# Spreading the fp4 quantization of the weights over the attention steps of the first stage, and moving the gate products and the next batch's norm with it

## The chip, the cores and the metric

The kernel runs on all 8 cores of one Trainium2 chip. Each core computes two of the 16 batches with its own copy of the weights, and no core waits for another. The metric is the device time of the slowest core, in microseconds (us). Lower is better.

## The reference, cut to what matters

For every batch (512 tokens of 128 features) two blocks follow one another:

```python
xn = layernorm(x)
x1 = x + attention(xn) + ffn_fp4(xn)             # block 0
xn2 = layernorm(x1)
out = x1 + mamba(xn2) + experts(xn2)             # block 1

# attention: 8 query heads, one shared key and value projection
logits = Q_h K^T;  O_h = softmax(logits) V;  Y = sum_h O_h proj_o[h]
# ffn_fp4: every operand is quantized blockwise to fp4 and back (16 values share a scale)
scale = max(|block|) / 6;  q = GRID[searchsorted(MID, |v / scale|)] * sign(v) * scale
gate = q(xn) q(w_gate)^T;  up = q(xn) q(w_up)^T
h = silu(gate) * up;  y = q(h) q(w_down)^T
```

The code takes xn for both uses, the attention and the gated network of block 0. Block 1 (a selective scan over 16 states, and 8 experts of which each token uses two) is not touched by the change.

## The kernel before, in words

The order of work is written out by hand. Each core goes through three stages: `one_a` (block 0 of the first batch), `both` (block 0 of the second batch woven into block 1 of the first) and `one_b` (block 1 of the second batch). Every engine walks the same list of `(kind, n)` entries and issues only its own part of each. Within an engine the order is strict: an instruction that waits holds back all that stand behind it. Between engines only semaphores order the work.

The change lies in `one_a`. Its backbone is 38 attention steps, of which the first 32 each bring a tile of 128 query tokens of one head (8 heads x 4 tiles). In step s:

- TensorE makes the scores of tile s (`a1`, three matmuls in `split_product`, L1058 to L1060) into one of two score banks. In every fourth step it also makes the queries of the next head (`queries`) into one of two further banks, TP[0] and TP[1], which the transposes use too. Then it transposes the probabilities of tile s-3 (`turn`, L1066) into the next TP bank, and multiplies transposed probabilities of the head before with the values (L1143).
- VectorE takes the row maximum of the scores (`neg_max`, L1511) and the reciprocal of the row sums of tile s-1 (`rsum`, L1516). In every fourth step it makes the low part of the next queries (`low`, L1477, tile `GT_lo`), and that instruction frees the TP bank.
- ScalarE copies the transposed probabilities out of their bank (`PT`, L784), takes the exponential of tile s-1 (L832), which frees a score bank, and multiplies the odd tiles by `rsum` (L841).
- GpSimd, called POOL in the profile, multiplies the even tiles by `rsum` (`divide`, L659).

Between the steps stands everything else that the first batch needs, by the tables at the top of the file. `FIRST_AFTER[s]` names what follows step s:

- `w_fp4_*` quantizes all weights of the fp4 network at once in the tile `hb`, 128 x 1120 values, on VectorE: six parts j = 0 to 5, where part 0 finds the scales (L1403 to L1406), part 1 divides by them (L1408), part 2 finds each value's exponent in two instructions (L1410, L1411), parts 3 and 4 round by adding and subtracting (L1413, L1415) and part 5 multiplies the scales back (L1417). It then releases `wq_ready`. `W_FP4` says which parts go together.
- `w_turn`: TensorE transposes the quantized weights in three groups, all through one bank (YB), so each group waits until ScalarE has copied the one before into `guT` and `wdT` (L753).
- `a_fp4a` to `a_fp4d` quantize xn into `xq` (tile u): parts 0 and 2 on VectorE, the others on POOL. `a_turn_q` transposes it to `xqT`, and ScalarE copies `xin` to `xres`.
- `w_half*` halves `W1T`; `(VALUES + GATES)[s]` places one value product (`VO`) after each of the steps 0 to 7 and one gate or up product (L1105) after each of the steps 8 to 15. The gate products write their result over `hb`.

`HID_FP4_AT[0]` = (18, 21) puts the quantization of the hidden values (128 x 1408) on VectorE behind steps 18 and 21; POOL does the division in step 18 and the rounding in steps 21, 23 and 25. It ends with `hq_ready`, for which TensorE waits at `HQ_AT` = 29 before it transposes the hidden values (L1124). `NORM_AFTER` puts the norm of the second batch into the same steps: statistics (`a_stats`), normalization (`a_norm`, L1450) and the four parts of its quantization. The square root between the first two is a POOL instruction (L624), which stands in POOL's queue behind the `divide` of that step.

## Time and profile before

| | us |
|---|---|
| Median of 3 runs | 444.57 |
| Lowest, highest | 442.72, 450.24 |
| Profiled execution, whole | 444.62 |
| Its span on the slowest core (core 2) | 442.8 |
| Spans of the eight cores | 437.2 to 442.8 |
| `one_a` on core 2, from its first matmul to the copy of its result | 10.3 to 127.7 |
| TensorE busy over the span | 333.4 (75%) |
| VectorE busy over the span | 357.7 (81%) |
| ScalarE, POOL busy | 218.6 (49%), 175.8 (40%) |

The span runs from the first instruction to the last on a core. The remaining 1.8 us of the execution lie outside it. A busy share over the whole span says little here, since the three stages have different limits. A row of a timeline gives the start, the duration, the engine, the line, the operation and in brackets the idle time before it with what ended it. The records of consecutive instructions of an engine overlap by up to 0.15 us, so the distance between two starts is the price of an instruction, rather than its duration.

### The profile page before, as it was taken

Reading aid. Unit: us, or ns where it says so; the run is one execution under the profiler, and the core shown is the slowest. Engines: PE = TensorE matmul, PEld = TensorE weight load, DVE = VectorE, ACT = ScalarE, POOL = GpSimd, SP = SyncE. Lnnn points to the kernel's source line nnn. Section 1 sums busy time; section 2 is a strip of 40 time slices with the busy share of each in tenths; the row PEclk is TensorE's granted clock in tenths of the full one; section 3 lists DMA queues with packets and bytes.
Section 4 is the critical chain, followed back from the end, with each engine's and each line's share of the span. In section 5 each row is a group of like instructions: output and inputs, shape, how many; then the busy total and the mean of one; then the engine's idle time right before and its main releaser. Section 6 shows DMA issues by size and latency. Waiting matters only on the chain.

```text
span 442.8 us, 3817 instructions; the slowest of 8 cores (437.2 to 442.8 us)
## 1 busy us (share of the span) xinstructions
PE 333.4 (75%) x1131; PEld 186.8 (42%) x1131; DVE 357.7 (81%) x537; ACT 218.6 (49%) x402; POOL 175.8 (40%) x131
## 2 busy tenths in 40 slices
PE   0885899959979969797988879824258737778776
PEld 0654666636637544454644444302223212233234
DVE  2399255894246686989998999999898799999996
ACT  1355767646716668675666567321015533333330
POOL 2025212575502004373231231342340867777771
PEclk9998999997998998988999999868569969999999
DMA  7900000000000000342415458442005576434200
GB/s 208 301 7 2 24 0 1 0 0 2 0 0 3 0 0 6 69 147 47 73 53 113 71 60 106 81 87 47 0 0 104 139 193 138 121 96 119 73 1 24
DMA packets 14661, 27.88 MB, mean 63 GB/s; under 512 B 1824, under 2 KB 3168, under 8 KB 14256
## 3 DMA queue, kind: packets, MB, share of 16 engines
q1 hardware_dynamic: 13584, 26.96, 27.1%
q10 hardware_dynamic: 1056, 0.67, 0.5%
q8 instruction: 9, 0.15, 0.1%
q14 instruction: 12, 0.10, 0.1%
HBM read 26.94 MB, written 0.69 MB: 62 GB/s over the span
## 4 chain that ended last, share of the span: by engine, by line
DVE 38%; PE 29%; issue 18%; ACT 6%; POOL 6%; DMA 2%; DVEq 0%; SPq 0%; POOLq 0%; ACTq 0%
DVE hst L1704 9%; PE bank L1143 8%; PE bank L1066 4%; DVE hst L1715 4%; POOL xs L671 4%; PE bank L1058 3%; PE bank L1060 3%; PE bank L1059 3%; DVE xs L1696 2%; DVE neg_max L1511 2%; DMA VO<-in_attn_o 2%; DVE m_g L1661 2%; PE bank L1105 2%; DVE hst L1565 1%; DVE xn L1450 1%
## 5 line engine op out<-in xcount | busy, mean ns | idle before, releaser
L671 POOL TENSOR_TENSOR xs<-xs,hst 128x512 f32<-128x512 f32 x32 | 41.7, 1303 | 105.1 <-DVE hst L1715 105.1
L1143 PE MATMUL bank<-PT,VO 128*128 128x512 f32 x128 | 67.9, 621 | 2.6 <-ACT PT L784 2.6
L1511 DVE TENSOR_REDUCE neg_max<-bank 128x1 f32<-128x512 f32 x64 | 43.7, 684 | 23.1 <-PE bank L1060 22.5
L832 ACT ACTIVATE Pb<-bank,neg_max 128x512 f32<-128x512 f32 x64 | 44.1, 689 | 32.8 <-DVE neg_max L1511 32.6
L659 POOL TENSOR_TENSOR Pb<-Pb,rsum 128x512 f32<-128x512 f32 x22 | 25.8, 1172 | 85.7 <-DVE rsum L1516 85.7
L1066 PE MATMUL bank<-ident,Pb 128*128 128x128 f32 x256 | 40.7, 284 | 16.1 <-DVE GT_lo L1477 15.5
L1058 PE MATMUL bank<-xnT_hi,GT_hi 128*128 128x512 f32 x64 | 47.0, 735 | 4.5 <-ACT Pb L832 2.9
L1066 PEld LDWEIGHTS bank<-ident,Pb 128*128 128x128 f32 x256 | 32.9, 147 | 34.2 <-issue 27.8
L784 ACT ACTIVATE PT<-bank 128x512 f32<-128x512 f32 x64 | 38.0, 594 | 10.4 <-PE bank L1066 10.0
L1704 DVE TENSOR_TENSOR_SCAN hst<-dA,dBx 128x1024 f32<-128x1024 f32 x16 | 41.2, 2574 | 0.3 <-ACT dA L920 0.3
L1704 DVE TENSOR_TENSOR_SCAN hst<-bank,dBx 128x1024 f32<-128x1024 f32 x16 | 36.4, 2277 | 0.0
L1715 DVE TENSOR_TENSOR hst<-hst,BCs 128x1024 f32<-128x1024 f32 x26 | 32.4, 1246 | 0.4
L841 ACT ACTIVATE Pb<-Pb,rsum 128x512 f32<-128x512 f32 x42 | 30.2, 720 | 1.7 <-DVE rsum L1516 1.7
L1293 PE MATMUL bank<-hst,ident 128*128 128x512 f32 x32 | 18.0, 644 | 17.3 <-DVE hst L1715 17.3
L927 ACT ACTIVATE hqT<-bank 128x512 f32<-128x512 f32 x20 | 11.8, 594 | 33.4 <-PE bank L1226 33.4
L920 ACT ACTIVATE bank<-delta,A_c 128x1022 f32<-128x1022 f32 x16 | 17.9, 1117 | 20.3 <-DVE hst L1704 12.3
L1060 PE MATMUL bank<-xnT_hi,GT_lo 128*128 128x512 f32 x64 | 26.6, 416 | 0.0
L1059 PE MATMUL bank<-xnT_lo,GT_hi 128*128 128x512 f32 x64 | 26.6, 415 | 0.0
L920 ACT ACTIVATE dA<-delta,A_c 128x1022 f32<-128x1022 f32 x16 | 18.3, 1145 | 16.5 <-DVE hst L1704 16.5
L1143 PEld LDWEIGHTS bank<-PT,VO 128*128 128x128 f32 x128 | 20.8, 197 | 7.7 <-issue 7.1
L1711 DVE TENSOR_TENSOR dBx<-u,BCs 128x1024 f32<-128x1024 f32 x17 | 22.4, 1317 | 0.0
L681 POOL TENSOR_TENSOR dBx<-u,BCs 128x1024 f32<-128x1024 f32 x9 | 21.2, 2354 | 2.0 <-DVE dBx L1711 2.0
(236 smaller groups left out, 727.5 us busy)
## 6 DMA issues: line engine op xcount, KB each, us to landing
BCs<-rows SPq DMA_DIRECT2D x26, 512.0 KB, 6.3
Pb<-rows SPq DMA_DIRECT2D x6, 512.0 KB, 4.9
wB<-rows SPq DMA_DIRECT2D x8, 256.0 KB, 4.6
PT<-rows SPq DMA_DIRECT2D x8, 256.0 KB, 6.8
W1T<-in_W SPq DMA_DIRECT2D x1, 1024.0 KB, 10.1
W2T<-in_W SPq DMA_DIRECT2D x1, 1024.0 KB, 12.7
W3T<-in_W SPq DMA_DIRECT2D x1, 1024.0 KB, 15.3
VO<-in_attn_q SPq DMA_DIRECT2D x1, 576.0 KB, 6.5
```

Of the source, the lines that this page charges most:

```text
L671: pool.tensor_tensor(y[:, 1, :], y[:, 1, :], hst[:, k % 2, 1, :], ALU.add).then_inc(y_added.sem, 1)
L784: act.activation(dst, part(tp_bank(use, a)), ACT.Copy).then_inc(tp_sem(use, a), 1)
L832: act.activation(Pb[:, p % 4, :], lg_bank(f"s{p}", a)[:], ACT.Exp, bias=neg_max[:, p % 4:p % 4 + 1], accum_out=psum_row[:, p % 4:p % 4 + 1 ...
L920: act.activation(dA_of(k, b)[:, :, 1:S], delta[:, :, 1:S], ACT.Exp, scale=A_c[:, k:k + 1]).then_inc(dA_ready.sem, 1)
L1058: pe.matmul(q, lhs_hi, rhs_hi, start=True, stop=False)
L1059: pe.matmul(q, lhs_hi, rhs_lo, start=False, stop=False)
L1060: return pe.matmul(q, lhs_lo, rhs_hi, start=False, stop=True)
L1066: ins = pe.transpose(q[:, t * P:(t + 1) * P], src(t), ident[:])
L1143: ins = pe.matmul(YA[:], VO[:, m, h * P:(h + 1) * P], PT[:, h % 2, m, :], start=(h == 0 and m == 0), stop=(h == NH - 1 and m == NT - 1))
L1511: dve.tensor_reduce(neg_max[:, s % 4:s % 4 + 1], lg_bank(f"s{s}", a)[:], AX.X, ALU.max, negate=True).then_inc(max_ready.sem, 1)
L1704: dve.tensor_tensor_scan(flat(hst[:, k % 2]), flat(dA_of(k, b)), flat(dBx[:, k % 2]), 0.0, ALU.mult, ALU.add).then_inc(scan_done.sem, 1)
L1715: dve.tensor_tensor(hst[:, k % 2], hst[:, k % 2], bc_of(k, b)[:, 1:2, :].broadcast_to([P, NHALF, S]), ALU.mult).then_inc(hC_ready.sem, 1)
```

## The change

The weights' fp4 goes from four entries to six, one part after each of the steps 1 to 3 and 5 to 7 (part 2 has two instructions). The weights' transposes go from step 6 to steps 8 and 9 and use three different banks, so that no group waits for ScalarE's copy of the one before; the copies become entries of their own behind steps 9 and 10. `a_turn_q` goes from step 7 to 10. The gate products start behind step 11 in place of 8, and the wait for the copied weights goes from `a_turn_q` to the first of them. The hidden values' quantization goes two steps later, the next batch's statistics and normalization one step earlier, and its first quantizing part one step later. No instruction is added or removed on any of the four engines.

```diff
--- before.py
+++ after.py
@@ -34,16 +34,19 @@
 T_LAG = 3
 PV_LAG = 4
 
-HID_FP4_AT = ((18, 21), (8, 13))
+HID_FP4_AT = ((20, 23), (8, 13))
 HQ_AT = 29
 DOWN_AT = 34
 
-NORM_AFTER = (22, 23, 27, 29, 30, 31, 35)
-
-FIRST_AFTER = {0: ["w_fp4_0"], 1: ["a_fp4a"], 2: ["w_fp4_1"], 3: ["w_fp4_2", "a_fp4b"], 4: ["w_fp4_3", "a_fp4c"], 5: ["a_fp4d"],
-               6: ["w_turn"], 7: ["a_turn_q"], 10: ["w_half0"], 12: ["w_half1"], 14: ["w_half2"], 16: ["w_half3"]}
-
-W_FP4 = {"w_fp4_0": (0,), "w_fp4_1": (1,), "w_fp4_2": (2, 3), "w_fp4_3": (4, 5)}
+NORM_AFTER = (21, 22, 28, 29, 30, 31, 35)
+
+FIRST_AFTER = {0: ["a_fp4a"], 1: ["w_fp4_0"], 2: ["w_fp4_1"], 3: ["w_fp4_2", "a_fp4b"], 4: ["a_fp4c"], 5: ["w_fp4_3", "a_fp4d"],
+               6: ["w_fp4_4"], 7: ["w_fp4_5"], 8: ["w_turn0"], 9: ["w_turn1", "w_turn2", "w_copy0"], 10: ["a_turn_q", "w_copy1", "w_copy2"],
+               12: ["w_half0", "halve"], 14: ["w_half1"], 16: ["w_half2"], 18: ["w_half3"]}
+
+W_FP4 = {f"w_fp4_{j}": (j,) for j in range(6)}
+
+GATES_FIRST = 11
 
 VALUES_PER_STEP = 2
 GATES_FROM = 4
@@ -148,7 +151,9 @@
 
         one_a = [("a_stats", 0), ("a_norm", 0), ("w_qk", 0), ("a_turn_x", 0), ("a_query", 0), ("w_vo", 0)]
         for s in range(A_STEPS):
-            one_a += [("a1", s), ("a2", s)] + [(w, 0) for w in FIRST_AFTER.get(s, []) + (VALUES + GATES)[s:s + 1]]
+            one_a += [("a1", s), ("a2", s)] + [(w, 0) for w in FIRST_AFTER.get(s, []) + VALUES[s:s + 1]]
+            if s >= GATES_FIRST:
+                one_a += [(w, 0) for w in GATES[s - GATES_FIRST:s - GATES_FIRST + 1]]
             one_a += [(w, 1) for w, at in zip((*NORM, "a_turn_x"), NORM_AFTER) if at == s]
         one_a += [("a_epi1", 0), ("a_epi2", 0), ("x1_stats", 0), ("a_query", 1), ("x1_norm", 0)]
 
@@ -505,7 +510,8 @@
         rows = lambda dram: dram.rearrange("(a n) -> a n", a=1)
 
         N_ST_ATT = 4
-        ST = lambda n: (YA, H1, YB, H2)[n] if n < N_ST_ATT else YB
+        N_ST = N_ST_ATT + 3
+        ST = lambda n: (YA, H1, YB, H2, YB, H1, H2)[n]
 
         block = ctx.enter_context(nc.Block())
 
@@ -690,7 +696,7 @@
 
             def walk(order, a, b):
                 for kind, n in order:
-                    if kind == "w_turn":
+                    if kind == "halve":
                         halve_weights()
                     elif kind == "a_stats":
                         norm(var_a, rstd_a, var_sb_a, rstd_sb_a, a + n, 1)
@@ -753,8 +759,6 @@
                     ins = act.activation(dst, src, ACT.Copy, scale=scale)
                 ins.then_inc(st_free, 1)
 
-            st = lambda: ST(n_st[0])
-
             def high(dst):
 
                 n_st[0] += 1
@@ -763,12 +767,16 @@
 
             for o in (0, 4):
                 high(Wqk_hi[:, o:o + 4, :])
-            def fp4_weights():
-                q = st()[:].rearrange("p (t g c) -> p t g c", t=2, g=2)
-                empty([(guT[:, 0, 0:2 * P].rearrange("p (t c) -> p t c", t=2), q[:, :, 0, :], 0.5),
-                       (guT[:, 1, 0:2 * P].rearrange("p (t c) -> p t c", t=2), q[:, :, 1, :], 1.0)])
-                empty([(guT[:, 0, 2 * P:FF], st()[:, 0:FT[2]], 0.5), (guT[:, 1, 2 * P:FF], st()[:, P:P + FT[2]], 1.0)])
-                empty([(wdT[:, 0:2, :], st()[:, 0:2 * P], 1.0), (wdT[0:FT[2], 2, :], st()[0:FT[2], 2 * P:3 * P], 1.0)])
+            def copy_weights(i):
+                bank = ST(N_ST_ATT + i)
+                if i == 0:
+                    q = bank[:].rearrange("p (t g c) -> p t g c", t=2, g=2)
+                    empty([(guT[:, 0, 0:2 * P].rearrange("p (t c) -> p t c", t=2), q[:, :, 0, :], 0.5),
+                           (guT[:, 1, 0:2 * P].rearrange("p (t c) -> p t c", t=2), q[:, :, 1, :], 1.0)])
+                elif i == 1:
+                    empty([(guT[:, 0, 2 * P:FF], bank[:, 0:FT[2]], 0.5), (guT[:, 1, 2 * P:FF], bank[:, P:P + FT[2]], 1.0)])
+                else:
+                    empty([(wdT[:, 0:2, :], bank[:, 0:2 * P], 1.0), (wdT[0:FT[2], 2, :], bank[0:FT[2], 2 * P:3 * P], 1.0)])
 
 
             def decay():
@@ -951,8 +959,8 @@
                     elif kind == "w_vo":
                         for o in (0, 4):
                             high(Wvo_hi[:, o * P:(o + 4) * P])
-                    elif kind == "w_turn":
-                        fp4_weights()
+                    elif kind.startswith("w_copy"):
+                        copy_weights(int(kind[-1]))
                     elif kind == "w1":
                         late_b, k = late_unit(n)
                         m1(k, late_b)
@@ -1009,21 +1017,24 @@
                     pe.matmul(q[:], pvT, poT[:, o:o + 4, :], start=True, stop=True).then_inc(st_full, 1)
 
 
-            def fp4_weights():
-                pe.wait_ge(wq_ready, 1)
-                q = fill()
-                for t in range(2):
+            def turn_weights(i):
+                if i == 0:
+                    pe.wait_ge(wq_ready, 1)
+                    pe.wait_ge(st_free, N_ST_ATT)
+                else:
+                    pe.wait_ge(pro_sem(VALUES[-3 + i][2:]), pro_done(VALUES[-3 + i][2:], 0))
+                q = ST(N_ST_ATT + i)
+                if i == 0:
+                    for t in range(2):
+                        for g in range(2):
+                            o = (2 * t + g) * P
+                            ins = pe.transpose(q[:, o:o + P], gu_raw[:, t, g, :], ident[:])
+                elif i == 1:
                     for g in range(2):
-                        o = (2 * t + g) * P
-                        ins = pe.transpose(q[:, o:o + P], gu_raw[:, t, g, :], ident[:])
-                ins.then_inc(st_full, 1)
-                q = fill()
-                for g in range(2):
-                    ins = pe.transpose(q[:, g * P:g * P + FT[2]], gu_raw[0:FT[2], 2, g, :], ident[0:FT[2], 0:FT[2]])
-                ins.then_inc(st_full, 1)
-                q = fill()
-                for i, f in enumerate(FT):
-                    ins = pe.transpose(q[0:f, i * P:(i + 1) * P], wd_raw[:, i * P:i * P + f], ident[:])
+                        ins = pe.transpose(q[:, g * P:g * P + FT[2]], gu_raw[0:FT[2], 2, g, :], ident[0:FT[2], 0:FT[2]])
+                else:
+                    for i, f in enumerate(FT):
+                        ins = pe.transpose(q[0:f, i * P:(i + 1) * P], wd_raw[:, i * P:i * P + f], ident[:])
                 ins.then_inc(st_full, 1)
 
 
@@ -1080,8 +1091,6 @@
 
 
             def a_turn_q(a):
-                if a == 0:
-                    pe.wait_ge(st_free, n_st[0])
                 pe.wait_ge(xq_ready.sem, xq_ready.now(a, 1))
                 turn(lambda t: xq[:, t, :], "xqT", a)
 
@@ -1101,6 +1110,8 @@
                 t = g // 2
                 if g == 0:
                     pe.wait_ge(tp_sem("xqT", a), tp_done("xqT", a))
+                    if a == 0:
+                        pe.wait_ge(st_free, N_ST)
                 q = pro_fill(GATES[g][2:], a)
                 pe.matmul(q[:, 0:FF], xqT[:, t * P:(t + 1) * P], guT[:, g % 2, :], start=True, stop=True).then_inc(pro_full.sem, 1)
 
@@ -1330,8 +1341,8 @@
                         queries(0, a + n)
                     elif kind == "w_vo":
                         values_weights()
-                    elif kind == "w_turn":
-                        fp4_weights()
+                    elif kind.startswith("w_turn"):
+                        turn_weights(int(kind[-1]))
                     elif kind == "w1":
                         late_b, k = late_unit(n)
                         m1(k, late_b)
```

**VectorE, weights' fp4.** First the kernel before, from the exponents of the weights (behind step 3) to the last part (behind step 4), then the changed one, from step 4 to the last part behind step 7. `hb` are the weights, `u` is the quantized xn.

```order
L1410 TENSOR_SCALAR hqT<-hb 128x1120
L1411 TENSOR_SCALAR hqT<-hqT 128x1120
L1413 TENSOR_TENSOR hb<-hb,hqT 128x1120
L1410 TENSOR_SCALAR u<-u 128x512
L1411 TENSOR_SCALAR u<-u 128x512
L1511 TENSOR_REDUCE neg_max<-bank 128x1
L1516 RECIPROCAL rsum<-psum_row 128x1
L1477 TENSOR_TENSOR GT_lo<-bank,GT_hi 128x512
L1415 TENSOR_TENSOR hb<-hb,hqT 128x1120
L1417 TENSOR_TENSOR hb<-hb,qs 128x1120
```

```order
L1522 TENSOR_REDUCE neg_max<-bank 128x1
L1527 RECIPROCAL rsum<-psum_row 128x1
L1488 TENSOR_TENSOR GT_lo<-bank,GT_hi 128x512
L1522 TENSOR_REDUCE neg_max<-bank 128x1
L1527 RECIPROCAL rsum<-psum_row 128x1
L1424 TENSOR_TENSOR hb<-hb,hqT 128x1120
L1522 TENSOR_REDUCE neg_max<-bank 128x1
L1527 RECIPROCAL rsum<-psum_row 128x1
L1426 TENSOR_TENSOR hb<-hb,hqT 128x1120
L1522 TENSOR_REDUCE neg_max<-bank 128x1
L1527 RECIPROCAL rsum<-psum_row 128x1
L1428 TENSOR_TENSOR hb<-hb,qs 128x1120
```

A row maximum now stands ahead of each of the last three parts, and the `GT_lo` of step 4 comes ahead of all three instead of two.

**ScalarE around `a_turn_q`.** Before, the copies of the weights (`guT`, `wdT`) stand in step 6 and those of `xqT` and `xres` in step 7. In the changed kernel the first pair of `guT` copies stands behind step 9, and all others between the exponential of step 9's tile and the probabilities' copy of step 11.

```order
L753 ACTIVATE guT<-bank 128x256 x2
L753 ACTIVATE guT<-bank 128x96 x2
L753 ACTIVATE wdT<-bank 128x256
L753 ACTIVATE wdT<-bank 96x128
L810 ACTIVATE VO<-bank 128x512
L784 ACTIVATE PT<-bank 128x4x128
L832 ACTIVATE Pb,psum_row<-bank,neg_max 128x512
L841 ACTIVATE Pb<-Pb,rsum 128x512
L784 ACTIVATE xqT<-bank 128x512
L801 ACTIVATE xres<-xin 128x512
L810 ACTIVATE VO<-bank 128x512
```

```order
L759 ACTIVATE guT<-bank 128x256 x2
L792 ACTIVATE PT<-bank 128x4x128
L840 ACTIVATE Pb,psum_row<-bank,neg_max 128x512
L792 ACTIVATE xqT<-bank 128x512
L809 ACTIVATE xres<-xin 128x512
L759 ACTIVATE guT<-bank 128x96 x2
L759 ACTIVATE wdT<-bank 128x256
L759 ACTIVATE wdT<-bank 96x128
L792 ACTIVATE PT<-bank 128x4x128
L840 ACTIVATE Pb,psum_row<-bank,neg_max 128x512
L849 ACTIVATE Pb<-Pb,rsum 128x512
L827 ACTIVATE m_th<-bank 128x352
```

The probabilities' copy of step 11 now stands behind six other copies.

**POOL around the hidden values' fp4 and the next batch's norm.** The kernel before, then the changed one. `hb` are now the hidden values, `rstd_sb_a` is the square root for the next batch's norm, `Pb` a `divide`.

```order
L642 TENSOR_TENSOR hb<-hb,qs 128x1408
L659 TENSOR_TENSOR Pb<-Pb,rsum 128x512 x2
L648 TENSOR_TENSOR hb<-hb,hqT 128x1408
L624 TENSOR_TENSOR rstd_sb_a<-var_sb_a,neg_half 128x4
L659 TENSOR_TENSOR Pb<-Pb,rsum 128x512
L651 TENSOR_TENSOR hb<-hb,hqT 128x1408
L659 TENSOR_TENSOR Pb<-Pb,rsum 128x512
L654 TENSOR_TENSOR hb<-hb,qs 128x1408
```

```order
L648 TENSOR_TENSOR hb<-hb,qs 128x1408
L665 TENSOR_TENSOR Pb<-Pb,rsum 128x512
L630 TENSOR_TENSOR rstd_sb_a<-var_sb_a,neg_half 128x4
L665 TENSOR_TENSOR Pb<-Pb,rsum 128x512
L654 TENSOR_TENSOR hb<-hb,hqT 128x1408
L665 TENSOR_TENSOR Pb<-Pb,rsum 128x512
L657 TENSOR_TENSOR hb<-hb,hqT 128x1408
L665 TENSOR_TENSOR Pb<-Pb,rsum 128x512
L660 TENSOR_TENSOR hb<-hb,qs 128x1408
```

The square root now comes ahead of the two rounding instructions, and behind the division by the scales and one `divide`.

## Rows read from the trace of the kernel before

**Rows 1.** Busy time of each engine in four stretches of core 2.

```profile
core 2: us, PE busy (x) PEld busy (x) DVE busy (x) ACT busy (x) POOL busy (x), PEclk, DMA share, GB/s
22.00:36.00 14.00, 10.80 (x46) 7.43 (x44) 12.96 (x21) 8.48 (x19) 3.56 (x3) 1.00 0.01 6
36.00:54.00 18.00, 13.31 (x58) 9.22 (x59) 9.71 (x17) 10.53 (x26) 7.83 (x8) 0.91 0.06 16
...
79.00:100.00 21.00, 15.57 (x68) 10.09 (x67) 19.15 (x38) 12.29 (x27) 13.57 (x7) 0.94 0.00 0
100.00:127.00 27.00, 26.98 (x107) 16.44 (x105) 8.48 (x21) 15.27 (x33) 11.46 (x9) 0.92 0.00 1
```

**Rows 2.** Waits of TensorE from 20 to 127 us: total, times, longest.

```profile
PE bank L1066 <- DVE GT_lo L1477: 8.6, 2, 4.8
```

**Rows 3.** Timeline of TensorE: starts of single groups in `one_a`.

```profile
61.39 0.66 PE L1058 MATMUL bank<-xnT_hi,GT_hi 128*128 128x512 f32 x1
...
77.19 0.79 PE L1058 MATMUL bank<-xnT_hi,GT_hi 128*128 128x512 f32 x1
...
79.18 0.79 PE L1058 MATMUL bank<-xnT_hi,GT_hi 128*128 128x512 f32 x1
...
99.50 1.08 PE L1066 MATMUL bank<-ident,Pb 128*128 128x128 f32 x4 [4.83 <-DVE GT_lo L1477]
```

**Rows 4.** Chain of waits, one step of TensorE, and the first hidden transposes: start, time.

```profile
54.58 0.44 PE bank L1066 x4
55.02 0.86 PE bank L1143 x2
...
110.04 0.44 PE bank L1124 x4
```

**Rows 5.** Timeline of VectorE, quantization of the weights, and one `GT_lo`.

```profile
30.18 1.74 DVE L1408 TENSOR_TENSOR hb<-hb,qs 128x1120 f32<-128x1120 f32 x1
...
39.69 2.29 DVE L1417 TENSOR_TENSOR hb<-hb,qs 128x1120 f32<-128x1120 f32 x1
...
63.89 0.69 DVE L1477 TENSOR_TENSOR GT_lo<-bank,GT_hi 128x512 fp32r<-128x512 f32 x1 [0.57 <-ACT GT_hi L789]
```

**Rows 6.** Timeline of POOL in both quantizations.

```profile
38.55 2.25 POOL L651 TENSOR_TENSOR u<-u 128x512 f32<-128x512 f32 x1
...
82.06 2.60 POOL L642 TENSOR_TENSOR hb<-hb,qs 128x1408 f32<-128x1408 f32 x1 [3.69 <-DVE qs L1406]
...
88.43 3.20 POOL L648 TENSOR_TENSOR hb<-hb,hqT 128x1408 f32<-128x1408 f32 x1 [0.83 <-DVE hqT L1411]
92.34 1.04 POOL L624 TENSOR_TENSOR rstd_sb_a<-var_sb_a,neg_half 128x4 f32<-128x4 f32 x1 [0.72 <-DVE var_sb_a L1444]
93.36 1.04 POOL L659 TENSOR_TENSOR Pb<-Pb,rsum 128x512 f32<-128x512 f32 x1
94.36 3.15 POOL L651 TENSOR_TENSOR hb<-hb,hqT 128x1408 f32<-128x1408 f32 x1
```

**Rows 7.** Timeline of VectorE, hidden values and the norms.

```profile
79.16 1.60 DVE L1403 TENSOR_REDUCE qs<-hb 128x88 f32<-128x1408 f32 x1
...
81.90 0.68 DVE L1511 TENSOR_REDUCE neg_max<-bank 128x1 f32<-128x512 f32 x1
...
85.82 0.88 DVE L1410 TENSOR_SCALAR hqT<-hb 128x1408 int32<-128x1408 int32 x1
...
88.27 0.68 DVE L1511 TENSOR_REDUCE neg_max<-bank 128x1 f32<-128x512 f32 x1
...
89.82 1.83 DVE L1439 TENSOR_TENSOR mom_a<-stat_a 128x4 f32<-128x4 f32 x1
...
93.49 4.61 DVE L1450 TENSOR_SCALAR xn<-xin,mom_a,rstd_sb_a 128x128 f32<-128x128 f32 x4 [0.56 <-POOL rstd_sb_a L624]
...
132.00 1.12 DVE L1450 TENSOR_SCALAR xn<-x,mom_b,rstd_sb_b 128x128 f32<-128x128 f32 x4 [0.41 <-POOL rstd_sb_b L624]
```

**Rows 8.** Timeline of ScalarE: the copy of the transposed xq.

```profile
48.90 0.60 ACT L784 ACTIVATE xqT<-bank 128x512 f32<-128x512 f32 x1 [0.37 <-PE bank L1066]
```

## The prediction, on record before the changed kernel ran

> **What bounds the kernel now.** I read the busy time by stretch first, then the waits of TensorE, then the timelines at the places where it waits. All of the change lies in the first stage, and the second stage can't start before the first ends, so an earlier end there moves everything behind it. [Rows 1] shows the limits. TensorE is idle for 3.2 us from 22 to 36, 4.7 us from 36 to 54 and 5.4 us from 79 to 100, 13.3 us in all, and hardly at all between (between 54 and 79 and after 100 it is busy throughout). In the stretches where it idles VectorE is nearly full: 12.96 of 14 us and 19.15 of 21 us. Between them VectorE has room. So the stage has a VectorE-bound piece at its start (the weights' fp4) and one near step 22 (hidden values and next norm), and a TensorE-bound one between and behind. [Rows 2] names the waits: 8.6 us of the 13.3 are two waits for `GT_lo`, the instruction that frees a transposes' bank. The longer took 4.83 us [rows 3], so the other took 3.8. TensorE also ran at the lower of its two levels, 1.2 GHz in place of 2.4, after both: the mean granted clock is 0.91 in 36 to 54, and 0.94 and 0.92 in the last two stretches [rows 1]. At the low level a microsecond does half a microsecond's work, so that is 0.09 x 18 = 1.6 us lost for the first. For the second, TensorE began its transposes at 99.50 and came to those of the hidden values, four steps on, at 110.04 [rows 3, 4]. Four steps at the high level take 4 x 1.99 = 8.0 us (79.18 - 77.19 = 1.99, [rows 3]), so 2.5 us were lost.
>
> What lengthens VectorE's work is POOL. L1417 started at 39.69 and took 2.29 us, but POOL's L651 had run until 38.55 + 2.25 = 40.80. Counted from there it took 1.18 [rows 5, 6]. L1439, on 128 x 4 values, took 1.83 us and ended at 91.65, POOL's L648 at 88.43 + 3.20 = 91.63 [rows 6, 7]. The normalization L1450 took 4.61 us beside POOL's 3.15, against 1.12 for the same form alone [rows 6, 7]. So 1.18 is what one fp4 part on 1120 values costs alone.
>
> **First part: steps 0 to 19.** TensorE's work is the same in amount, so the time of step 19's scores, 79.18 before [rows 3], moves by what happens to the 7.9 us idle and 1.6 us of low clock ahead of it, 9.5 us.
>
> - Waits for the exponentials in steps 1 to 4: the order ahead of them changes little. Of the 3.2 us of the first stretch 1.3 are the head of the `GT_lo` wait (it ended 4 us later, in the next), and the other 1.9 stay.
> - The 3.8 us wait for `GT_lo` in step 4: ahead of it one rounding part leaves (1.18), and the division by the scales (L1408, 1.74) no longer meets POOL's first quantizing instruction, which now comes a step earlier (1.74 - 1.18 = 0.56). 2.1 us stay.
> - Parts 3 to 5, one each behind steps 5 to 7: each costs 1.18, with a `neg_max` and `rsum` of 0.67 ahead, and each can meet one POOL instruction of 1.04 to 1.3. At worst 3.1 us a step, and a step with a value product costs TensorE 1.8 to 2.7. They roughly keep pace, so the weights are quantized at about 43.2 and TensorE reaches their transposes (behind step 8) at about 44.5. I cost this at nothing. If POOL is in the way each time it costs up to 1 us.
> - The waits for ScalarE's copies between the three groups of transposes, and the one behind `a_turn_q`, about 2.1 us, vanish: three banks, and queries no longer come right behind `a_turn_q`. Three idles less also spare three refills of about 0.15 us (the overlap of records), 0.4.
> - New: step 11's transposes need the bank whose copy `PT` ScalarE can do only after `xqT`, `xres` and four copies of weights. At 0.5 us for each of the two long ones (start to start; the record of 0.60 overlaps the next, [rows 8]) and 0.25 for each short one, then 0.5 for `PT` itself, that is 2.5 us behind `a_turn_q`, during which TensorE has 0.7 us of scores. The stall is 1.8 us, with the bounds 0.9 (if the short copies cost nothing) and 2.5.
> - The low clock (1.6) goes if the 2.1 us wait leaves the clock alone.
>
> Left: 1.9 + 2.1 + 1.8 = 5.8 of 9.5, and 0.4 of refills are spared. Gain 4.1 us. Step 19 starts at 75.1. Bounds: 1.5 (low clock stays, POOL always in the way) and 5.5.
>
> **Second part: steps 20 to 29.** From here I follow VectorE and POOL, one behind the other. With 1.99 for a step without extras, step 20 starts at 77.1. `GT_lo` ends 3.2 us behind its step's start (61.39 to 63.89 + 0.69, [rows 3, 5]): 80.3. Then:
>
> 1. Part 0 of the hidden values: 81.90 - 79.16 = 2.74 [rows 7]. 83.0.
> 2. POOL's division by the scales 2.60, then one `divide` 1.04 [rows 6]. 86.7. The statistics of the next batch lie beside it, as they can wait.
> 3. The square root 1.04 [rows 6], 87.7, and the normalization, now with POOL waiting for VectorE and not running: 1.12 in place of 4.61 [rows 7]. 88.9 with a handover.
> 4. `neg_max` and `rsum`, 0.67, and part 2 of the hidden values, 88.27 - 85.82 = 2.45 [rows 7] with one `divide` in its way as before. 92.0.
> 5. Step 24's `neg_max`, `rsum` and `GT_lo`: TensorE's transposes are released at 93.3, against 99.50 [rows 3]. It has waited some 2.2 us there, and some 1.5 us in step 23 for the `divide` behind POOL's 2.60.
> 6. POOL rounds: 3.20, a `divide` 1.04, 3.15, a `divide` 1.04, 2.60 [rows 6], 11.0 us. With handovers `hq_ready` comes at 103.2.
>
> TensorE reaches the transposes of the hidden values in step 29 at 93.3 + 8.0 = 101.3, and so waits 1.9 us for POOL: this wait is new, and it ends the chain. They started at 110.04 before [rows 4]. Gain: 110.0 - 103.2 = **6.8 us**. Behind them TensorE was fully busy until the end of the stage (26.98 of 27 us, [rows 1]) and has the same work, so the 6.8 us reach its end. Of them 4.1 come from the first part, 2.1 from what VectorE does up to step 24 (3.5 in the normalization, less what now stands ahead of it), 2.5 from the low clock, and POOL's chain takes back 1.9. The quantization of the next batch's xn moves one step later and meets POOL's last multiplication, about 1.8 us of delay on VectorE in steps 28 and 29. Nothing waits for it: two score banks are ahead. The halving of `W1T` and of `inT` has a deadline at the stage's end only. SP's second load of x waits for `xres`, some 2 us later in the program, and is wanted some 30 us behind.
>
> One thing rests on who goes first when POOL ends an instruction and both want to go on. In the rows L1417 waited for L651 and POOL had waited before it, so they seem to alternate. The Trainium skill (SBUF — State Buffer, "Who interferes with whom") says that the order of issue decides, and the other blocks for the whole instruction. By that rule the second small instruction of the statistics waits for POOL's `divide`, the square root comes 0.4 us later, and the sum is 6.4; if VectorE's small instructions go through together it stays at 6.8.
>
> **Behind the first stage** nothing is edited. The profiled execution took 444.6 us, 1.8 more than its span, and stands at the median of the runs shown (444.57). 444.6 - 6.8 = **437.8 us**.
>
> **Rivals.**
>
> *Less is gained (chance 0.22).* The 2.1 us wait in step 4, or the two in steps 23 and 24, still bring the low clock, or POOL's chain is late. After idles of 3.8 and 4.8 us it fell; what 2 us do the rows here don't settle. One spell costs 1.6 us [rows 1]; in the first part it delays all. Against: they are half as long. Two such costs: 437.8 + 3.2 = 441 us.
>
> *More is gained (0.27).* VectorE passes POOL where I let it wait, the normalization is ready before POOL's `divide`, and POOL's chain starts 1 us earlier. The first part then gives its 5.5, which is 1.4 more, and the transposes of step 29 start at 103.2 - 1.0 - 1.4 = 100.8: 9.2 us, or 435.4. For it: I charge nearly every meeting with POOL. Against: `hq_ready` has 11.0 us of POOL behind step 23 whatever else improves.
>
> *Slower (0.06).* The clock doesn't hold. The change replaces two long idles of TensorE by six of 0.6 to 2.2 us (steps 3, 4, 5, 11, 23, 24) and one at step 29. If each brings a spell at 1.2 GHz that costs 1.6 us, that is 7 x 1.6 = 11 us, all of it on top of the forecast, which has none: 437.8 + 11 = 449 us. It decides from five such spells on. Against it: the stretch 22 to 36, with idles of its own, was granted 1.00 [rows 1].
>
> The Trainium skill (TensorE: Matmul & The Clock Gate, "A second HAM failure mode: psum-queue depth-cycling") tells of a kernel whose frequent short idles between groups of matmuls made the clock go back and forth. By that rule this rival would be the outcome.
>
> *The change is swallowed (0.05).* The second stage could wait for something that doesn't come earlier, such as weights. I see none: they are asked for at the very start of the program. 444.6 us.
>
> **How the numbers follow.** The forecast has 0.40. The range from 434.5 to 442.0 takes it in with its bounds (first part 1.5 to 5.5, order at the port 0.4) and most of the two neighbours, and leaves 0.2 outside. Faster by over 2% means below 435.7 us, about what a measurement of this kernel can tell from no change. Most of "more" and a tenth of the forecast lie there: 0.26. Slower by over 2%, above 453.5, is the far end of the third rival: 0.03. Within 2%: 0.71.
>
> **What would show it.** `GT_lo` of step 4 near 36 us and TensorE's wait there of about 2 us; last part of the weights' fp4 near 43; a wait of nearly 2 us for `PT` ahead of step 11's transposes; L1450's successor at about 1.1 us in place of 4.6; TensorE's wait for POOL's last multiplication of `hb` by the scales ahead of the hidden transposes, at about 103; granted clock above 0.95 in 79 to 100. Wrong would be: the norm still over 3 us, a wait for `wq_ready` of over 1 us in step 8, or later stages whose length changes by over 2 us.

## The result, and the profile after

The changed kernel took **437.67 us** (median of four executions, 437.12 to 437.99) against 444.44 for the kernel before. The ratio is 0.986, with a 95% interval from 0.983 to 0.989. That is a real gain of 6.8 us (4.9 to 7.6 by the interval), and it is less than 2%. The forecast was 437.8.

The profiled execution took 437.83 us, its span on the slowest core (now core 1) 436.0. The eight cores lie between 432.6 and 436.0. Busy time by stretch of core 1, to be set beside [rows 1] (columns as there):

```profile
22.00:36.00 14.00, 10.55 (x47) 7.40 (x48) 13.51 (x27) 9.75 (x21) 5.66 (x5) 1.00 0.00 1
36.00:54.00 18.00, 16.20 (x79) 11.11 (x78) 9.63 (x16) 13.42 (x34) 9.04 (x7) 1.00 0.06 16
...
79.00:100.00 21.00, 17.27 (x74) 10.42 (x71) 16.03 (x39) 12.97 (x30) 15.64 (x9) 1.00 0.00 1
100.00:127.00 27.00, 22.26 (x88) 13.71 (x88) 12.15 (x31) 10.71 (x23) 9.12 (x8) 0.91 0.00 1
```

From 36 to 54 TensorE is idle for 1.8 us in place of 4.7, from 79 to 100 for 3.7 in place of 5.4, and the granted clock is 1.00 in both. VectorE's first piece is fuller than before (13.51 of 14 us). The last stretch now reaches past the stage's end, so its 22.26 can't be set beside the 26.98 of before. Waits of TensorE from 15 to 125 us, in total, times and longest, where [rows 2] had 8.6, 2, 4.8 for the first of them:

```profile
PE bank L1077 <- DVE GT_lo L1488: 3.6, 2, 2.0
...
PE bank L1077 <- ACT PT L792: 1.8, 1, 1.8
...
PE bank L1135 <- POOL hb L660: 1.5, 1, 1.5
...
PE bank L1077 <- POOL Pb L665: 1.3, 1, 1.3
```

In TensorE's timeline the same waits stand at their places. The first row is in step 11. The next two are the starts of steps 19 and 20: the queries, which TensorE makes in every fourth step (0, 4, 8 and so on), stand behind the second of them, at 75.97. Then come step 23, the release that was at 99.50 [rows 3], and the hidden transposes that were at 110.04 [rows 4]:

```profile
51.87 0.63 PE L1077 MATMUL bank<-ident,Pb 128*128 128x128 f32 x4 [1.79 <-ACT PT L792]
...
73.00 0.66 PE L1069 MATMUL bank<-xnT_hi,GT_hi 128*128 128x512 f32 x1
...
74.87 0.80 PE L1069 MATMUL bank<-xnT_hi,GT_hi 128*128 128x512 f32 x1
...
75.97 0.39 PE L1069 MATMUL bank<-xnT_hi,Wqk_hi 128*128 128x512 f32 x1
...
84.64 0.66 PE L1077 MATMUL bank<-ident,Pb 128*128 128x128 f32 x4 [1.30 <-POOL Pb L665]
...
91.93 0.63 PE L1077 MATMUL bank<-ident,Pb 128*128 128x128 f32 x4 [1.66 <-DVE GT_lo L1488]
...
101.54 0.66 PE L1135 MATMUL bank<-ident,hb 128*128 128x128 f32 x4 [1.47 <-POOL hb L660]
```

VectorE from the hidden values' scales to the norm (these answer to [rows 7]) and POOL beside it ([rows 6]):

```profile
77.48 0.69 DVE L1488 TENSOR_TENSOR GT_lo<-bank,GT_hi 128x512 fp32r<-128x512 f32 x1 [0.55 <-ACT GT_hi L797]
78.09 1.61 DVE L1414 TENSOR_REDUCE qs<-hb 128x88 f32<-128x1408 f32 x1
...
82.39 1.22 DVE L1450 TENSOR_TENSOR mom_a<-stat_a 128x4 f32<-128x4 f32 x1
83.53 0.15 DVE L1451 TENSOR_TENSOR mom_a<-stat_a 128x4 f32<-128x4 f32 x1
83.61 1.00 DVE L1452 SCALAR_TENSOR_TENSOR mom_a<-stat_a 128x4 f32<-128x4 f32 x1
...
86.30 1.12 DVE L1461 TENSOR_SCALAR xn<-xin,mom_a,rstd_sb_a 128x128 f32<-128x128 f32 x4 [0.56 <-POOL rstd_sb_a L630]
```

```profile
81.00 2.59 POOL L648 TENSOR_TENSOR hb<-hb,qs 128x1408 f32<-128x1408 f32 x1 [4.94 <-DVE qs L1417]
83.55 1.04 POOL L665 TENSOR_TENSOR Pb<-Pb,rsum 128x512 f32<-128x512 f32 x1
85.15 1.04 POOL L630 TENSOR_TENSOR rstd_sb_a<-var_sb_a,neg_half 128x4 f32<-128x4 f32 x1 [0.56 <-DVE var_sb_a L1455]
...
98.88 2.60 POOL L660 TENSOR_TENSOR hb<-hb,qs 128x1408 f32<-128x1408 f32 x1
```

The normalization takes 1.12 us in place of 4.61, and POOL's last multiplication ends at 101.48 and releases the hidden transposes.

**Where the 6.8 us of span came from.** I measure on each core from ScalarE's first copy of the queries (`GT_hi`, near 17 us) to the hidden transposes, to the stage's end (VectorE's copy of the next batch's first `xqT`), and to the end of the span. From core 2 before to core 1 after, the slowest in each: start +0.1, the stage 8.4 shorter, and all that lies behind it 1.5 longer. As means over the eight cores the stage is 7.2 us shorter, and what follows went from 314.7 to 316.5, 1.8 longer. So more was gained in the stage than I forecast, and part of it wasn't seen at the end. The experiments ask where in the stage it was gained, and whether the change made the rest longer.

### The profile page after: what moved, and what is told of

It is laid out like the page before. It is cut to its first block, busy times and chain, and to the rows that moved or that the text cites. A ratio compares the mean times of both kernels' runs of the same rounds, so it can differ in the third digit from the quotient of the medians.

```text
span 436.0 us, 3819 instructions; the slowest of 8 cores (432.6 to 436.0 us)
## 1 busy us (share of the span) xinstructions
PE 328.9 (75%) x1131; PEld 183.7 (42%) x1131; DVE 356.1 (82%) x537; ACT 217.6 (50%) x402; POOL 177.6 (41%) x131
## 4 chain that ended last, share of the span: by engine, by line
DVE 39%; PE 27%; issue 16%; POOL 7%; ACT 5%; DMA 5%; DVEq 0%; SPq 0%; POOLq 0%; ACTq 0%
DVE hst L1715 12%; PE bank L1154 6%; DVE hst L1726 4%; PE bank L1077 4%; PE bank L1069 3%; PE bank L1071 3%; PE bank L1070 3%; DVE m_g L1672 3%; POOL xs L677 3%; DMA BCs<-rows 3%; DVE xs L1707 2%; DVE neg_max L1522 2%; DMA VO<-in_attn_o 2%; PE bank L1116 2%; DVE hst L1576 1%
## 5 line engine op out<-in xcount | busy, mean ns | idle before, releaser
L1154 PE MATMUL bank<-PT,VO 128*128 128x512 f32 x128 | 66.6, 610 | 2.5 <-ACT PT L792 2.5
L665 POOL TENSOR_TENSOR Pb<-Pb,rsum 128x512 f32<-128x512 f32 x22 | 27.8, 1266 | 59.2 <-DVE rsum L1527 59.2
L1069 PE MATMUL bank<-xnT_hi,GT_hi 128*128 128x512 f32 x64 | 43.9, 686 | 4.7 <-ACT Pb L840 3.1
L1077 PEld LDWEIGHTS bank<-ident,Pb 128*128 128x128 f32 x256 | 31.9, 145 | 33.3 <-issue 26.3
L1715 DVE TENSOR_TENSOR_SCAN hst<-dA,dBx 128x1024 f32<-128x1024 f32 x16 | 42.1, 2631 | 0.0
L1071 PE MATMUL bank<-xnT_hi,GT_lo 128*128 128x512 f32 x64 | 25.7, 402 | 0.0
L1070 PE MATMUL bank<-xnT_lo,GT_hi 128*128 128x512 f32 x64 | 25.6, 400 | 0.0
L1722 DVE TENSOR_TENSOR dBx<-u,BCs 128x1024 f32<-128x1024 f32 x17 | 23.3, 1370 | 0.0
```

Source lines behind the costliest of these rows:

```text
L1069: pe.matmul(q, lhs_hi, rhs_hi, start=True, stop=False)
L1070: pe.matmul(q, lhs_hi, rhs_lo, start=False, stop=False)
L1071: return pe.matmul(q, lhs_lo, rhs_hi, start=False, stop=True)
L1077: ins = pe.transpose(q[:, t * P:(t + 1) * P], src(t), ident[:])
L1154: ins = pe.matmul(YA[:], VO[:, m, h * P:(h + 1) * P], PT[:, h % 2, m, :], start=(h == 0 and m == 0), stop=(h == NH - 1 and m == NT - 1))
L1715: dve.tensor_tensor_scan(flat(hst[:, k % 2]), flat(dA_of(k, b)), flat(dBx[:, k % 2]), 0.0, ALU.mult, ALU.add).then_inc(scan_done.sem, 1)
```

## The experiments

Two measures beside the time were taken for every kernel. "Transposes" is the start of the hidden transposes behind the first `GT_hi`, mean of the eight cores of the profiled execution. "Mean core" is the mean of the eight spans, over all executions. The time is that of the slowest core, the highest of eight values that differ by 3 to 7.5 us in one execution, so the mean core shows small gains better.

| kernel | time us | ratio (95%) | transposes | mean core |
|---|---|---|---|---|
| before | 444.3 to 444.7 | 1 | 90.5 | 439.6 |
| changed | 437.67 | 0.986 (0.983 to 0.989) | 83.3 | 433.4 |
| changed, again | 437.06 | 0.984 (0.982 to 0.985) | 83.6 | 433.1 |
| second part alone | 443.81 | 0.999 (0.997 to 1.000) | 88.4 | 438.6 |
| norm back | 439.82 | 0.991 (0.989 to 0.993) | 85.1 | 435.1 |
| one bank | 437.42 | 0.984 (0.982 to 0.986) | 84.0 | 433.1 |
| exponents behind step 4 | 437.71 | 0.985 (0.983 to 0.987) | 82.7 | 432.7 |
| copies early | 435.21 | 0.979 (0.978 to 0.981) | 82.2 | 430.9 |
| divisions on ScalarE | 434.48 | 0.977 (0.974 to 0.980) | 80.5 | 430.2 |
| copies and divisions | 432.08 | 0.972 (0.970 to 0.974) | 79.2 | 428.0 |
| the same, one step earlier | 431.36 | 0.970 (0.969 to 0.972) | 78.0 | 427.3 |
| all four edits | 430.45 | 0.969 (0.967 to 0.972) | 76.9 | 426.0 |

**1. The second part alone**, put on the kernel before:

```diff
-HID_FP4_AT = ((18, 21), (8, 13))
+HID_FP4_AT = ((20, 23), (8, 13))
-NORM_AFTER = (22, 23, 27, 29, 30, 31, 35)
+NORM_AFTER = (21, 22, 28, 29, 30, 31, 35)
```

> The kernel before with only the two numbers of the second part moved (hidden values' fp4 behind steps 20 and 23, next batch's statistics and normalization behind 21 and 22, quantization behind 28); the weights' fp4, their transposes and the gate products as before. Theory: step 19 starts where it did, near 79.2; the normalization takes 1.1 us; TensorE comes to the hidden transposes 2 to 3.5 us earlier than before, and the gain is 2.7 us, that is 441.8 us, ratio 0.994. Rival: nearly all of the 7 us of the stage come from the second part because the long wait and the low clock behind it go: over 5 us gained, 439.5 us or less. Second rival: moving the hidden values' fp4 two steps later costs as much as the normalization gives, 444 us.

The normalization took 1.12 us and the transposes came 2.1 us earlier, as the theory had it, but the time moved by 0.6 us only (ratio up to 1.000) and the mean core by 1.0. The number is that of the second rival (444), though its mechanism isn't seen in the stage. Why only 1.0 of the 2.1 us reaches the end in the mean of the executions stays open. In the changed kernel the hidden values' fp4, the normalization and the transposes all come 5.1 us earlier than in this one. So **5.1 of the stage's 7.2 us come from the first part and 2.1 from the second**, by the two profiles. The rival that gives the second part nearly everything fell. The first part can't be run without the second: the hidden values aren't complete by step 18 once the gate products start at step 11.

**2. The norm in its old steps**, on the changed kernel:

```diff
-NORM_AFTER = (21, 22, 28, 29, 30, 31, 35)
+NORM_AFTER = (22, 23, 28, 29, 30, 31, 35)
```

> The changed kernel with the next batch's normalization in its old steps (square root behind step 22, normalization behind step 23, as before); all else as changed. Theory: the normalization again runs beside POOL's rounding of the first hidden part, so it takes 4.3 to 4.7 us in place of 1.12, the rounding part ahead of TensorE's wait in step 24 comes some 3 us later, and the stage ends 2.5 to 3.5 us later than in the changed kernel: 440.5 us, ratio to the kernel before 0.991. Rival: POOL's chain (11 us from its first rounding on) sets the end of the stage and VectorE's 3.5 us lie beside it: the normalization is long but the hidden transposes start at most 0.7 us later, 438 us.

It took 439.82, some 2.5 us more than the changed kernel (437.67 and 437.06). Core 1 and core 0, TensorE:

```profile
91.89 0.63 PE L1077 MATMUL bank<-ident,Pb 128*128 128x128 f32 x4 [2.31 <-DVE GT_lo L1488]
100.57 0.66 PE L1135 MATMUL bank<-ident,hb 128*128 128x128 f32 x4 [0.54 <-POOL hb L660]
```

```profile
92.61 1.09 PE L1077 MATMUL bank<-ident,Pb 128*128 128x128 f32 x4 [3.92 <-DVE GT_lo L1488]
104.07 0.66 PE L1135 MATMUL bank<-ident,hb 128*128 128x128 f32 x4 [0.56 <-POOL hb L660]
```

Both theories hold, on different cores. The normalization takes 3.96 to 3.99 us. On cores 1, 3, 5 and 6 TensorE kept its clock behind the wait (on core 5 behind 3.92 us; on the other three it had been slow earlier and waited 2.3). There the transposes come only 0.6 us later than on the undisturbed cores of the changed kernel (83.2 against 82.6, core 5 counted from its start, which was 1.0 late): POOL had set their time, and its chain moved little. On cores 0, 2, 4 and 7 TensorE waited 3.9 us and the clock then fell to the 1.2 GHz level (mean granted 0.62 from 90 to 96 us on core 0), its steps came late, and POOL's `divide` had to wait for them. POOL on core 0:

```profile
100.42 1.04 POOL L665 TENSOR_TENSOR Pb<-Pb,rsum 128x512 f32<-128x512 f32 x1 [3.03 <-DVE rsum L1527]
```

On core 4 the transposes stand at 84.9, and on cores 0 and 2, where the clock had fallen in the first part too, at 87.6. So the move of the norm is worth 0.6 us by itself, and more by the low clock it avoids.

**3. One bank for the weights' transposes**, with the copies directly behind each. The second and third group also wait for the copy of the one before, in place of a value product; that line is left out here:

```diff
-        ST = lambda n: (YA, H1, YB, H2, YB, H1, H2)[n]
+        ST = lambda n: (YA, H1, YB, H2, YB, YB, YB)[n]
-9: ["w_turn1", "w_turn2", "w_copy0"], 10: ["a_turn_q", "w_copy1", "w_copy2"]
+9: ["w_copy0", "w_turn1", "w_copy1", "w_turn2", "w_copy2"], 10: ["a_turn_q"]
```

> The changed kernel with all three groups of the weights' transposes in the one bank of before, each group waiting for ScalarE's copy of the group ahead, the copies directly behind (one behind step 8's and two behind step 9's end). Theory: with the copies right behind their groups TensorE waits for two of them, about 0.7 to 1.5 us in all in step 9, but the copies also end earlier, so the wait of 1.8 us ahead of step 11's transposes shrinks by as much: the stage ends within 0.7 us of the changed kernel, 437.7 us, and the three banks by themselves give nothing. Rival: the three banks are what removed the 2.1 us of waits for copies, and with one bank they come back in full while the wait in step 11 stays: 439.5 us.

On core 1:

```profile
46.09 0.55 PE L1037 MATMUL bank<-ident,hb 128*128 128x128 f32 x3 [0.48 <-ACT guT L759]
50.84 0.63 PE L1077 MATMUL bank<-ident,Pb 128*128 128x128 f32 x4 [1.08 <-ACT PT L792]
```

The wait of 1.79 for `PT` is 1.08, and one of 0.48 for a copy has come. The time is 437.42, inside what the unaltered kernel gave. So one bank with early copies does as well as three banks with late ones. Three banks with early copies are faster (experiment 4), but `xres` moves there too, so what the banks would give beside early copies isn't shown.

**4. ScalarE's copies of the weights a step earlier, and `xres` behind step 11.** `a_xres` is ScalarE's copy of `xres`, taken out of its part of `a_turn_q`:

```diff
-9: ["w_turn1", "w_turn2", "w_copy0"], 10: ["a_turn_q", "w_copy1", "w_copy2"]
+9: ["w_turn1", "w_turn2", "w_copy0", "w_copy1", "w_copy2"], 10: ["a_turn_q"], 11: ["a_xres"]
```

> The changed kernel with ScalarE's copies of the weights' second and third bank placed behind step 9 (in place of step 10) and the copy of xres taken out from behind xqT and placed behind step 11. Theory: TensorE's wait of 1.8 us for the copy PT ahead of step 11's transposes falls to 0.5 us or less, and since everything up to step 19 is bound by TensorE there, step 20 starts 1.3 us earlier; the stage ends about 1.3 us earlier, 436.4 us. Rival: the gain of the first part is eaten by VectorE and POOL, which are behind by their own work in steps 20 to 29, and the stage ends where it did, within 0.3 us: 437.7 us. Second rival: the copies in step 9 delay the exponentials of step 10, and a wait of the same size appears one or two steps earlier: 437.7 us as well, with step 20 at the same place.

On core 1:

```profile
49.18 0.63 PE L1083 MATMUL bank<-ident,Pb 128*128 128x128 f32 x4 [0.57 <-ACT PT L792]
```

The wait fell from 1.79 to 0.57 us, the transposes came 1.1 us earlier in the mean and 1.2 on undisturbed cores, and the time fell by 1.9 to 2.5 us. Both rivals fell: this wait, which the change brought, was on the path. The mean core gained 2.2 to 2.5 us; about 1 us of it isn't in the transposes, and where it comes from stays open.

**5. Four divisions on ScalarE:**

```diff
+SCALAR_DIVIDES = (20, 22, 24, 26)
-            return p % 2 == 0 and p < NSTEP and (a == 0 or p + 2 < STEPS_AFTER[len(B_PROLOGUE) - 1])
+            return p % 2 == 0 and p < NSTEP and not (a == 0 and p in SCALAR_DIVIDES) and (a == 0 or p + 2 < STEPS_AFTER[len(B_PROLOGUE) - 1])
```

> The changed kernel with the divisions of four probability tiles (20, 22, 24, 26), which POOL does between its parts of the hidden values' fp4, on ScalarE. POOL's chain from its first rounding to the last multiplication loses two of its 1.04 us pieces. Theory: POOL's chain ended the wait ahead of the hidden transposes (1.5 us), and the division stood ahead of TensorE's wait of 1.3 us in step 23, so 1.5 to 2.5 us go: 435.7 us. Rival: ScalarE is as full as TensorE there, its exponentials come later by as much as POOL gains, and the time stays at 437.7 us or rises by up to 1 us.

POOL's three long instructions now follow each other (core 1):

```profile
88.94 3.19 POOL L655 TENSOR_TENSOR hb<-hb,hqT 128x1408 f32<-128x1408 f32 x1 [3.69 <-DVE hqT L1423]
92.21 3.19 POOL L658 TENSOR_TENSOR hb<-hb,hqT 128x1408 f32<-128x1408 f32 x1
95.48 2.59 POOL L661 TENSOR_TENSOR hb<-hb,qs 128x1408 f32<-128x1408 f32 x1
```

TensorE has no wait ahead of the hidden transposes any more. They come 2.8 to 3.1 us earlier in the mean (3.2 on the undisturbed core 5), and the time is 434.48, 2.6 to 3.2 us less. The rival fell. Of the 3.2 us, 1.6 are gained by the start of step 29 and the rest is the wait for POOL in that step. That POOL's chain ended the stage of the changed kernel is shown by this.

**6. Both, and one step earlier.** First edits 4 and 5 together, then with `HID_FP4_AT` at 19 and 22 and the norm's statistics at 20.

> The changed kernel with both edits of the two runs before this one: ScalarE's weight copies behind step 9 with xres behind step 11, and the divisions of tiles 20, 22, 24 and 26 on ScalarE. Each alone moved the hidden transposes by 1.2 and 3.2 us. Theory: the first lies ahead of step 20 and the second behind it, so they add: hidden transposes 4.4 us earlier than in the changed kernel, 433.0 us, ratio 0.974. Rival: POOL's chain has a part that starts from something other than step 20, so that only the longer counts: 434.5 us as with the divisions alone.

> Copies and divisions moved as in the kernel ahead of it, and also the hidden values' fp4 and the next batch's norm one step earlier (19 and 22, statistics 20, normalization 21). Theory: TensorE has no wait for POOL left once the divisions are on ScalarE, so an earlier start brings nothing, and VectorE's rounding lies nearer to the last gate products: within 0.5 us of the kernel ahead of it. Rival: POOL's chain still ends the wait ahead of the hidden transposes, and a step earlier gives up to 1.5 us more.

On undisturbed cores the transposes stand at 78.2, the forecast 4.4 us earlier. Together the edits took 432.08, the mean core 5.1 to 5.4 us less than the changed kernel, against 2.2 to 2.5 and 2.9 to 3.2 for each: they add. One step earlier gave 0.7 us more of time, and 1.3 us in the mean of the transposes (1.2 on undisturbed cores). TensorE waits 0.6 us for `GT_lo` where it had waited 0.95, and 0.17 us in place of 1.14 for an exponential that stands behind a row maximum, so the step earlier relieves VectorE, which the theory had taken to be no limit there. This theory was wrong in the transposes and just over its bound in the time; the rival's cause, a wait for POOL ahead of the hidden transposes, isn't there either.

**7. The changed kernel again.**

> The changed kernel once more, unaltered, beside the two that follow. Theory: what lies behind the first stage was 1.8 us longer (mean of the cores) in the changed kernel's profile than in that of the kernel before by chance of where the spells at 1.2 GHz fall, since its length goes from 312 to 318 us from core to core in every kernel; so the mean over the cores of this profile is between 314.0 and 316.5 us, the hidden transposes are where they were (82.6 or 84.2 us behind the first value product's rounding), and some three cores, not the same ones, lose 1.6 us ahead of the weights' transposes. Rival: the change itself lengthens the later stages: again 316.5 us or more, and the same cores as before.

What lies behind the stage took 314.8 us in the mean, not 316.5. Over the twelve profiled executions, before and changed, this mean lies between 314.2 and 316.5, and single cores between 311.6 and 318.2. The 1.8 us that the rest seemed to lose are an accident of that one execution. The transposes came at 82.6 or, where the clock had fallen, at 84.0 to 84.2; cores 1 and 4 stood outside these, since their `GT_lo` came 1.0 and 2.3 us later. Three cores lost 1.4 to 1.6 us ahead of the weights' transposes: 2, 5 and 6, where it had been 2, 3 and 7.

**8. The weights' exponents (part 2) behind step 4.**

```diff
-3: ["w_fp4_2", "a_fp4b"], 4: ["a_fp4c"]
+3: ["a_fp4b"], 4: ["w_fp4_2", "a_fp4c"]
```

> The changed kernel with one part of the weights' fp4 (the third one, two instructions of VectorE, 0.72 and 1.46 us) behind step 4 in place of step 3, so that GT_lo of step 4 comes 2.2 us earlier in VectorE's order. Theory: TensorE's wait of 2.0 us there goes to under 0.5 us, and with it the spell at 1.2 GHz that followed it on three cores of eight (1.6 us each); VectorE has the same work until the weights are quantized at 41.8, which TensorE now reaches with 0.3 us to wait; the stage ends 1.5 us earlier on the five cores and 3 us on the three: 435.5 us. Rival: VectorE is full from 22 to 42 us and bounds all of this piece, so the wait moves into steps 5 to 8 and the stage ends within 0.4 us of where it did on the five cores: 437.4 us.

The clock first. Core 1 and core 2 of the changed kernel, and core 2 of this one, from 31 to 38.5 us:

```profile
31.00:35.00 4.00, 2.12 (x11) 1.44 (x10) 3.90 (x8) 2.86 (x7) 2.40 (x2) 1.00 0.00 0
35.00:38.50 3.50, 3.38 (x18) 2.62 (x19) 3.46 (x6) 2.68 (x8) 3.42 (x4) 1.00 0.02 5
```

```profile
31.00:35.00 4.00, 2.04 (x9) 1.78 (x10) 3.96 (x8) 2.31 (x6) 3.28 (x3) 0.87 0.02 4
35.00:38.50 3.50, 3.50 (x15) 2.78 (x15) 3.11 (x4) 1.99 (x6) 2.37 (x2) 0.66 0.00 0
```

```profile
31.00:35.00 4.00, 3.57 (x20) 2.62 (x19) 3.93 (x6) 3.46 (x7) 2.74 (x2) 1.00 0.01 4
35.00:38.50 3.50, 2.33 (x12) 1.36 (x10) 3.46 (x6) 3.06 (x7) 3.20 (x2) 1.00 0.01 5
```

After the wait of 2.0 us the granted clock fell on core 2 and not on core 1. After the wait of 0.43 us that is left here it fell on none. The time follows the rival: VectorE is full (3.93 of 4 us), the wait splits into a 0.75 us wait for an exponential and a 0.41 us wait for POOL in the next steps, and the undisturbed cores come to the weights' transposes only 0.2 us earlier. The transposes' mean gains 0.6 to 0.9 us, the mean core 0.3 to 0.7, the slowest core nothing that can be measured.

**9. All four edits.**

> All four edits together: ScalarE's copies moved, four divisions on ScalarE, hidden values' fp4 and norm one step earlier, and the third part of the weights' fp4 behind step 4. Theory: what the one edit gives ahead of step 8 passes through, since TensorE and not VectorE sets the pace up to step 19: 1.5 us less than the 431.4 us of the kernel with three of them, 430 us. Rival: with TensorE 1.5 us earlier VectorE can't follow at step 20, and only 0.5 us arrives: 430.9 us.

430.45 lies between the two, 0.9 us below the kernel with three. The granted clock was 1.00 from 31 to 107 us on all eight cores. This is the fastest version, 14 us faster than the kernel before and some 7 faster than the changed one.

## Why the prediction came out as it did

**The sum.** 6.8 us was forecast and measured, but by errors that cancel, and that is luck. On the slowest core the stage gained 8.4 us, counted from `GT_hi`: 6.3 up to step 19 where 4.1 was forecast, and 2.1 behind it where 2.7 was. The rest then took 1.5 more by chance. What the change itself gives is 6.9 to 7.2 us in the mean of the cores' stages, and 6.2 to 6.5 us in the mean core.

**The step that failed: the size of the first part's gain.** Step 19's scores began at 73.00, not at 75.1 (79.18 before). That is 6.2 us in place of 4.1, beyond the bound of 5.5. TensorE's idle time left between 22 and 54 us was 5.25 us, against 5.8 in the sum, which gave 0.5 more. Another 1.0 lies ahead of step 1. Its scores, on core 2 before and on core 1 of the changed kernel:

```profile
23.91 0.39 PE L1058 MATMUL bank<-xnT_hi,GT_hi 128*128 128x512 f32 x1
```

```profile
22.88 0.40 PE L1069 MATMUL bank<-xnT_hi,GT_hi 128*128 128x512 f32 x1
```

The forecast was worked out on one core, whose step 0 took 3.50 us; on core 4 of the same execution it took 2.58. So this 1.0 is a difference between cores, not a gain of the change. In the mean of the eight cores, counted from `GT_hi`, step 19 came 5.1 us earlier (59.8 to 54.8), inside the bounds. Some 0.5 us are left on the slowest core, in TensorE's busy time; to which term they belong stays open.

The single waits held. The one for the `GT_lo` of step 4 was 1.99 (2.1 forecast), and that record ended at 34.96. The stall ahead of step 11's transposes was 1.79 (1.8), and experiment 4 showed that it was on the path. The last part of the weights' fp4 ended at 41.78, not 43.2, since POOL was delayed more than VectorE: its `divide` took 2.13 us where the same form takes 1.04, and VectorE's parts 1.31 to 2.05. That changed nothing, because TensorE reached the transposes at 43.86 all the same. The 2.1 us credited to waits for copies weren't due to the three banks: with one bank (experiment 3) a wait of 0.48 came back and the one for `PT` was 0.7 shorter.

**From step 20 on** all came some 2 us early. Step 20 began at 74.87 (77.1 forecast), and `GT_lo` ended at 78.17, which is 3.3 us behind the start of its step (3.2 forecast). Part 0 of the hidden values began at 78.09 and POOL's `divide` ended at 84.59 in place of 86.7. Of this 0.6 went again, below. The square root ended at 86.19 (87.7), the norm at 87.42 (88.9), the transposes were released at 91.93 (93.3), and POOL was done at 101.48 (103.2). The rival with more gain had a larger first part (5.5) in its sum, and this half of its cause came true; the other half, POOL's chain starting early because VectorE passes POOL, didn't. Its size (9.2 us) was near that of the stage on this core.

**The low clock of the first part: half right.** I let all of it go. It went on five cores and stayed on three, which was the condition of the rival with less gain. On those three the hidden transposes came 1.6 us later (84.2 against 82.6), and the slowest core wasn't among them.

**Who goes first at the port.** L1451 began at 83.53, just ahead of POOL's `divide` at 83.55, and took 0.15 us. L1452 came behind both and took 1.00 us in place of some 0.15: it ended with the `divide`, at 84.6. So it was the third small instruction that was blocked, not the second. The Trainium skill (SBUF — State Buffer, "Who interferes with whom") says that the order of issue decides and the other blocks for the whole instruction. The trace agrees: the `divide`, which had started first, kept its 1.04 us, and L1452 ended with it. By that rule I had the square root 0.4 us later and the sum at 6.4; it started 0.56 us behind the end of the `divide`.

**POOL ends the chain: held.** TensorE waited 1.47 us for it (1.9 forecast), and 8.1 us lay between the release at 91.93 and its natural arrival (8.0). Experiment 5 took the wait away and the time fell by the forecast amount and more.

**Later stages unchanged: held in the mean of several executions, not in the profiled one.** I had called a change of over 2 us wrong; it was 1.5 on the slowest core. Experiment 7 shows 314.8 against 314.7.

**The slower rival: not the outcome.** Of the idles it counts, only that of 2.0 us for the `GT_lo` of step 4 brought a spell on several cores. Core 0 had one between 79 and 90 (granted 0.84), and it cost nothing, as TensorE waits for `GT_lo` and POOL behind it anyway: 0.75 us in place of 1.66 for the first. The Trainium skill (TensorE: Matmul & The Clock Gate, "A second HAM failure mode: psum-queue depth-cycling") tells of frequent short idles that make the clock go back and forth. By that rule spells would have followed one another; the trace of this stage disagrees, with at most one on a core.

## What to carry to other kernels

Before a gain is worked out from the rows of one core, hold that core's landmarks against those of the others: the waits here were forecast within 0.5 us, and yet the first part was 2.1 us off on the slowest core, 1.0 of it from a start that only some cores have. When two traces are compared, number the steps by what stands in them (here the queries of every fourth), since a step taken for its neighbour shifts all by 2 us. When a stage has a serial chain on a slow engine (POOL here), look for small pieces of other work between its links; moving four divisions of 1 us away brought the stage's hidden transposes 2.8 us earlier, more than the whole second part (2.1). Where the metric is the slowest of eight cores, judge a small edit by the mean of the cores and by landmarks in the trace too, since the slowest core changes from one execution to the next.

## What the runs showed of the hardware

**The fall of TensorE's clock after an idle varies from core to core, and is more frequent behind the longer idle.** Eight profiled executions have the same 2.0 us wait for the `GT_lo` of step 4: on 29 of their 64 cores the clock fell behind it, on the others it stayed at 1.00. In each of the 64 the wait is between 1.97 and 2.00 us. After the 3.8 us wait of the kernel before and of experiment 1 it fell on all sixteen, and after the wait of 0.43 us (experiments 8 and 9) on none of sixteen. Even 3.92 us didn't always bring it (core 5 of experiment 2). The length alone doesn't decide: behind the 1.79 us wait ahead of step 11's transposes it fell on none of the 40 cores that have it. A spell costs 1.6 us where TensorE is on the path. Which cores have it changes from one execution to the next with nothing altered.

**A spell can make another engine's chain late.** On core 0 of experiment 2 it stretched TensorE's steps, VectorE's `rsum` came late, and POOL, which had work in order behind a `divide`, stood idle for 3.03 us.
